# Cross-attention and a 4-bit feed-forward layer on eight cores: output weights in four transfers, the order of work on every engine laid out anew, two steps of the feed-forward moved

### What is the reference?

```python
def _layernorm(x, axis=-1, eps=1e-05):
    m = jnp.mean(x, axis=axis, keepdims=True)
    v = jnp.var(x, axis=axis, keepdims=True)
    return (x - m) / jnp.sqrt(v + eps)
...
        q = (x @ Wq).reshape(b, n, N_HEADS, HEAD_DIM)
        k, v = jnp.split(ctx @ Wkv, 2, axis=-1)
        k = k.reshape(b, ctx_n, N_HEADS, HEAD_DIM)
        v = v.reshape(b, ctx_n, N_HEADS, HEAD_DIM)
        q = apply_axial_rope(q, pos_map)
        k = apply_axial_rope(k, ctx_pos_map)
        scale = 1.0 / np.sqrt(HEAD_DIM).astype(np.float32)
        logits = jnp.einsum('bqhd,bkhd->bhqk', q, k) * scale
        w = jax.nn.softmax(logits, axis=-1)
        attn = jnp.einsum('bhqk,bkhd->bqhd', w, v)
        attn = attn.reshape(b, n, N_HEADS * HEAD_DIM)
        return attn @ Wout + bout
...
        w_gu = _dequant_fp4(gate_up_packed, gate_up_scales, GROUP_SIZE)
        w_down = _dequant_fp4(down_packed, down_scales, GROUP_SIZE)
        gate_up = jnp.einsum('bsh,oh->bso', x, w_gu)
        gate, up = (gate_up[..., :I], gate_up[..., I:])
        h = jax.nn.silu(gate) * up
        y = jnp.einsum('bsi,hi->bsh', h, w_down)
        rms = jnp.sqrt(jnp.mean(y * y, axis=-1, keepdims=True) + EPS)
        return y / rms
    x = x + _L0_xattn_ref(_layernorm(x, axis=-1), ctx_1024, fside_BxSx2_0, fside_BxSx2_0, L0_xattn_Wq, L0_xattn_Wkv, L0_xattn_Wout, L0_xattn_bout)
    x = x + _L0_ffn_ref(_layernorm(x, axis=-1), L0_ffn_gate_up_packed, L0_ffn_gate_up_scales, L0_ffn_down_packed, L0_ffn_down_scales)
    return x
```

### Which lines change?

The output weights (`Wout`) are loaded by four transfers of 256 KB, each with a semaphore of its own, instead of one of 1 MB. The lists of calls of SyncE, GpSimd, ScalarE, VectorE and TensorE in the attention part are in another order; the calls are the same. In the feed-forward rounds, normalising a tile of the next chunk moves from step 7 to step 2, its transpose, high part and low part move from steps 2, 3 and 4 of rounds 7 to 10 to step 5 of rounds 6 to 9, and the low part of the last slice of `h` is computed by VectorE instead of GpSimd. The diff below has the first part of the lists of SyncE, GpSimd and TensorE and all of the rounds; the rest of those lists and those of ScalarE and VectorE are left out.

```diff
@@ -43,6 +43,7 @@
 LAG = 21
 BANKS = 3
 TINY = 1e-20
+LAST_LOW_AT = 7
 SQUARE_AFTER, ADD_AFTER = 1, 5
 RATIO_ROWS = (KI - 1) * DIM // 64
 
@@ -117,7 +118,7 @@
                for k in range(KD)]
     V_PARTS = [(sem.wv_loaded[k], tmp.wkv[:, k:k + 1, DIM:2 * DIM], c.wkv[0][:, k:k + 1, DIM:2 * DIM],
                 c.wkv[1][:, k:k + 1, DIM:2 * DIM]) for k in range(KC)]
-    O_PARTS = [(sem.wo_loaded, tmp.wo[:, k:k + 1, :], c.wo[0][:, k:k + 1, :], c.wo[1][:, k:k + 1, :])
+    O_PARTS = [(sem.wo_loaded[k], tmp.wo[:, k:k + 1, :], c.wo[0][:, k:k + 1, :], c.wo[1][:, k:k + 1, :])
...
@@ -270,104 +271,107 @@
                 sp.dma_start(tmp.wkv[:, k, DIM:2 * DIM], A_wkv[k * P:(k + 1) * P, DIM:2 * DIM]).then_inc(
                     sem.wv_loaded[k], 16)
 
-            def load_out_weights():
-                sp.dma_start(tmp.wo[:, :, :], A_wo.rearrange("(k p) n -> p k n", p=P)).then_inc(sem.wo_loaded, 16)
+            def load_out_weights(k):
+                sp.dma_start(tmp.wo[:, k, :], A_wo[k * P:(k + 1) * P]).then_inc(sem.wo_loaded[k], 16)
 
             def load_bias():
                 sp.dma_start(c.bout[:, :], A_bout.rearrange("(a n) -> a n", a=1).broadcast_to([P, DIM])).then_inc(
                     sem.bout_loaded, 16)
 
+            load_x(0)
             load_positions()
-            load_x(0)
+            load_ctx(0)
+            load_query_weights(0)
             load_key_weights(0)
-            load_ctx(0)
             load_key_weights(1)
-            load_query_weights(0)
             load_query_weights(1)
             load_query_weights(2)
             load_query_weights(3)
             load_value_weights(0)
+            load_x(2)
+            load_x(1)
+            load_value_weights(1)
             load_gate_up_scales()
-            load_x(2)
             load_ctx(1)
-            load_x(1)
+            load_out_weights(0)
+            load_out_weights(1)
+            load_ratios()
+            load_out_weights(2)
+            load_piece(0)
             load_x(3)
-            load_value_weights(1)
             spread_ones(1)
-            spread_ones(0)
-            load_piece(0)
-            load_out_weights()
-            spread_ones(2)
-            load_bias()
-            load_x(4)
             spread_k_high(0)
             spread_k_low(0)
             spread_q_high(0)
             spread_q_low(0)
+            load_out_weights(3)
             load_ctx(3)
+            load_bias()
             load_ctx(2)
+            spread_ones(0)
+            load_x(4)
+            load_x(5)
             spread_q_high(1)
             spread_q_low(1)
-            spread_shift(0, 0)
             spread_k_high(1)
             spread_k_low(1)
-            load_ctx(4)
-            load_x(5)
+            spread_shift(0, 0)
             spread_shift(0, 1)
+            spread_q_high(2)
+            spread_shift(1, 0)
+            spread_k_high(2)
+            spread_k_low(2)
+            spread_q_low(2)
             load_piece(2)
             load_piece(1)
-            spread_q_high(2)
-            spread_q_low(2)
-            spread_k_high(2)
-            spread_k_low(2)
-            spread_shift(1, 0)
             spread_shift(1, 1)
+            spread_ones(2)
...
@@ -452,61 +456,61 @@
 
                 pool.memset(tmp.lower[:, :], 1.0).then_inc(sem.lower_set, 1)
 
+            set_ones()
+            set_values()
+            ctx_lo(0)
             constants()
             rstd(0)
-            ctx_lo(0)
+            value_weight_low(0)
             rope_add_k(0)
-            value_weight_low(0)
+            value_weight_low(1)
             rope_add_q(0)
             rstd(1)
-            value_weight_low(1)
-            set_values()
+            rstd(2)
             ctx_lo(1)
-            set_ones()
             out_weight_low(0)
+            rope_add_q(1)
+            rope_add_k(1)
+            rstd(3)
             out_weight_low(1)
-            rope_add_q(1)
             out_weight_low(2)
             out_weight_low(3)
-            rope_add_k(1)
-            rstd(2)
-            rstd(3)
-            add_bias(0)
-            add_bias(1)
-            add_bias(2)
             ctx_lo(2)
             rope_add_q(2)
+            add_bias(0)
             rope_add_k(2)
+            rope_add_q(3)
+            add_bias(1)
             ctx_lo(3)
-            rope_add_q(3)
+            rstd(4)
+            add_bias(2)
             attn_lo(0)
             rope_add_k(3)
-            rstd(4)
+            add_bias(3)
             ctx_lo(4)
-            rstd(5)
+            add_bias(4)
             rope_add_q(4)
             attn_lo(1)
             rope_add_k(4)
-            add_bias(3)
+            rstd(5)
             ctx_lo(5)
...
@@ -1356,175 +1360,175 @@
 
 
 
+            keep_busy(16)
             x_transpose(0)
-            keep_busy(16)
             k_project(0)
             q_project(0, 0)
             q_project(0, 1)
             k_transpose(0)
             keep_busy(20)
+            keep_busy(9)
             q_transpose(0)
-            keep_busy(9)
+            v_project(0)
+            x_transpose(1)
             keep_busy(12)
-            x_transpose(1)
-            v_project(0)
             q_project(1, 0)
             q_project(1, 1)
             k_project(1)
             scores(0, 0)
             q_transpose(1)
+            scores(0, 1)
             keep_busy(6)
-            scores(0, 1)
-            keep_busy(13)
             shift_turn(0, 0)
             k_transpose(1)
             scores(0, 2)
+            keep_busy(13)
+            scores(0, 3)
             x_transpose(2)
             v_project(1)
-            scores(0, 3)
+            shift_turn(0, 1)
+            q_project(2)
+            scores(1, 0)
             turned(0, 0)
-            q_project(2)
-            shift_turn(0, 1)
-            values(0, 0)
+            k_project(2)
             turned(0, 1)
-            scores(1, 0)
-            k_project(2)
             scores(1, 1)
             q_transpose(2)
-            turned(0, 2)
+            values(0, 0)
             values(0, 1)
             values(0, 2)
             values(0, 3)
+            shift_turn(1, 0)
             k_transpose(2)
+            turned(0, 2)
+            x_transpose(3)
+            scores(1, 2)
             turned(0, 3)
-            shift_turn(1, 0)
-            x_transpose(3)
+            q_project(3, 0)
+            q_project(3, 1)
             values_half(0, 1)
-            scores(1, 2)
+            scores(1, 3)
+            turned(1, 0)
             v_project(2)
-            q_project(3, 0)
-            scores(1, 3)
-            q_project(3, 1)
             shift_turn(1, 1)
+            turned(1, 1)
             k_project(3)
             scores(2, 0)
-            turned(1, 0)
             q_transpose(3)
+            values_half(1, 0)
+            turned(1, 2)
             scores(2, 1)
-            turned(1, 1)
+            k_transpose(3)
             out_project(0, 0)
             shift_turn(2, 0)
-            k_transpose(3)
...
@@ -1746,7 +1750,7 @@
     def pool_round(self, pool, m, i):
         prev, cur, more = self.stages(m)
         for x, s, g, down in self.steps(m, i):
-            if s is not None and s % 2 == 1 and g == KD - 1:
+            if s is not None and s % 2 == 1 and g == KD - 1 and self.parts(s)[0:2] != (self.chunks - 1, KI - 1):
                 self.h_low(pool, *self.parts(s)[0:2])
             tile = self.tile_after(m, i, x, SQUARE_AFTER)
             if tile and cur:
@@ -1818,8 +1822,8 @@
                     self.act_scale(act, *self.parts(s), g)
             if x == 6 and (cur or i == 0) and (m, i) > (0, 0):
                 self.h_high(act, *self.parts(self.stream(m, i, 0) - 2)[0:2])
-            if x == 3 and more and i >= KI - CHUNK:
-                self.norm.high(act, m + 1, (m + 1) % 2, i - (KI - CHUNK))
+            if x == 5 and more and KI - CHUNK - 1 <= i < KI - 1:
+                self.norm.high(act, m + 1, (m + 1) % 2, i - (KI - CHUNK - 1))
             tile = self.tile_after(m, i, x, SQUARE_AFTER)
             if tile:
                 self.square(act, *tile)
@@ -1874,14 +1878,16 @@
                     self.dve_scale(dve, *self.parts(s), g)
             if down and down[1] < KI - 1:
                 self.rescale(dve, *down)
+            if not cur and i == 0 and x == LAST_LOW_AT:
+                self.h_low(dve, self.chunks - 1, KI - 1)
             tile = self.tile_after(m, i, x, ADD_AFTER)
             if tile:
                 self.residual(dve, *tile)
-            if x == 4 and more and i >= KI - CHUNK:
-                self.norm.low(dve, m + 1, (m + 1) % 2, i - (KI - CHUNK))
+            if x == 5 and more and KI - CHUNK - 1 <= i < KI - 1:
+                self.norm.low(dve, m + 1, (m + 1) % 2, i - (KI - CHUNK - 1))
             if x == 2 and more and i == 5:
                 self.norm.mean_variance(dve, m + 1)
-            if x == 7 and more and KI - CHUNK - 1 <= i < KI - 1:
+            if x == 2 and more and KI - CHUNK - 1 <= i < KI - 1:
```

(145 more changed lines are left out.)

357 lines of the change are left out of this document (164 added, 193 removed).

### What did one profiled run look like?

How to read it: one execution, slowest core, us unless ns; L and a number is a source line. 1 busy time by engine, 2 the same in 40 slices (tenths; PEclk the granted TensorE clock), 3 DMA queues, 4 the chain that set the end, 5 groups by cost and what they waited for, 6 DMA issues and landing times.

```text
span 312.3 us, 5717 instructions; the slowest of 8 cores (305.7 to 312.3 us)
## 1 busy us (share of the span) xinstructions
PE 288.1 (92%) x2068; PEld 226.5 (73%) x2068; DVE 248.5 (80%) x426; ACT 193.3 (62%) x317; POOL 98.9 (32%) x112
## 2 busy tenths in 40 slices
PE   0997897999999999999989999999899999999983
PEld 0895775777787767877767778887778778888852
DVE  5763588669989999999998648979988497776784
ACT  4524055424674537544567998777667897878754
POOL 2197464006070413646010232233111351313130
PEclk9999699579999999999999999999999999999998
DMA  5999235602545242432503920000000030000003
GB/s 132 329 260 197 75 136 141 167 21 63 175 125 173 57 137 88 124 136 74 172 4 55 243 83 2 0 0 2 2 0 2 0 135 0 2 0 0 3 0 134
DMA packets 16492, 26.96 MB, mean 86 GB/s; under 512 B 2960, under 2 KB 5072, under 8 KB 16464
## 3 DMA queue, kind: packets, MB, share of 16 engines
q1 hardware_dynamic: 16464, 26.59, 29.0%
HBM read 11.52 MB, written 2.12 MB: 44 GB/s over the span
## 4 chain that ended last, share of the span: by engine, by line
PE 71%; DVE 7%; DMA 6%; issue 4%; SPq 4%; POOL 4%; ACT 3%; POOLq 0%; ACTq 0%; DVEq 0%
PE scores L1910 8%; PE scores L1912 8%; PE misc_b L1227 7%; PE turned L1938 6%; PE turned L1321 5%; PE av_ps L1339 5%; PE misc_a L1227 5%; PE scores L1299 5%; PE misc_c L1227 4%; PE misc_a L1910 4%; PE misc_a L1912 4%; PE misc_b L1938 3%; DMA wq_raw<-in_L_xattn_Wq 3%; PE av_ps L1938 2%; SPq L167 2%
## 5 line engine op out<-in xcount | busy, mean ns | idle before, releaser
L1765 ACT ACTIVATE scores<-scores,gu_scale_columns 128x512 f32<-128x512 f32 x75 | 48.9, 661 | 18.4 <-PE scores L1912 18.4
L1731 POOL TENSOR_TENSOR h<-gated,h 128x512 fp32r<-128x512 f32 x22 | 28.4, 1289 | 88.4 <-ACT h L1788 88.4
L1910 PE MATMUL scores<-zT,w_gu 128*128 128x512 f32 x120 | 47.8, 399 | 0.4 <-DVE scores L1835 0.4
L909 DVE TENSOR_REDUCE shift<-scores 128x8 f32<-128x1024 f32 x32 | 39.0, 1218 | 10.3 <-PE scores L1299 10.0
L1912 PE MATMUL scores<-zT,w_gu 128*128 128x512 f32 x120 | 46.9, 391 | 0.0
L588 ACT ACTIVATE et<-turned 128x1024 f32<-128x1024 f32 x32 | 32.6, 1018 | 16.2 <-PE turned L1321 13.2
L1854 DVE TENSOR_TENSOR turned<-turned,ratio 128x512 f32<-128x512 f32 x40 | 27.6, 694 | 4.8 <-PE turned L1938 4.7
L1910 PEld LDWEIGHTS scores<-zT,w_gu 128*128 128x128 f32 x120 | 22.5, 188 | 8.4 <-DVE scores L1835 1.2
L1765 ACT ACTIVATE misc_a<-misc_a,gu_scale_columns 128x512 f32<-128x512 f32 x35 | 23.2, 662 | 8.1 <-PE misc_a L1912 8.1
L1227 PE MATMUL misc_a<-wkv,cT 128*128 128x512 f32 x96 | 27.5, 424 | 0.0
L1299 PE MATMUL scores<-kstack,qstack 48*128 48x128 f32 x256 | 21.8, 291 | 4.3 <-DMA qstack<-qT 3.5
(11 more groups left out here) (145 smaller groups left out, 585.3 us busy)
## 6 DMA issues: line engine op xcount, KB each, us to landing
kstack<-kT SPq DMA_DIRECT2D x48, 128.0 KB, 2.8
qstack<-qT SPq DMA_DIRECT2D x48, 128.0 KB, 2.8
ratio<-down_ratios SPq DMA_DIRECT2D x5, 512.0 KB, 10.6
x_all<-in_x SPq DMA_DIRECT2D x8, 256.0 KB, 5.8
out<-x_all SPq DMA_DIRECT2D x8, 256.0 KB, 2.1
packed<-in_L_ffn_gate_up_packed SPq DMA_DIRECT2D x5, 256.0 KB, 4.2
wkv_raw<-in_L_xattn_Wkv SPq DMA_DIRECT2D x4, 256.0 KB, 7.0
ctx<-in_ctx SPq DMA_DIRECT2D x8, 128.0 KB, 4.2
```

Of the source, the lines that this page charges most:

```text
L909: dve.tensor_reduce(b.shift[n % 2][:, d // 2, :, 4 * (d % 2):4 * (d % 2) + 4], by_half(S).rearrange("p b (i k) -> p b i k", k=P), AX.X, AL ...
L1731: engine.tensor_tensor(b.h[1][i % RING][:, :], b.gated[i % RING][:, :], b.h[0][i % RING][:, :].bitcast(F32), ALU.subtract).then_inc(sem.hl ...
L1765: act.activation(self.bank(s), self.bank(s), ACT.Copy, scale=self.scale(s, g)).then_inc(self.sem.act_scaled, 1)
L1910: self.nc.tensor.matmul(self.bank(s), w.gu[:, g, column:column + P], zT[1][:, g, :], start=(g == 0), stop=False, skip_group_check=True)
```

### How long did it take before?

| what | value |
|---|---|
| time, median of 3 runs | 314.02 us (310.93 to 314.04) |
| the profiled execution's own time | 314.11 us |
| its span, slowest core (core 0) | 312.3 us |
| spans of the eight cores | 305.7 to 312.3 us |
| mean granted TensorE clock, core 0 | 0.962 |
| mean granted TensorE clock, core 2 (span 305.7 us) | 0.989 |
| TensorE matmul busy | 288.1 us (92%) |
| VectorE busy | 248.5 us (80%) |
| ScalarE busy | 193.3 us (62%) |
| GpSimd busy | 98.9 us (32%) |

### Faster or slower?

The edit saved 3.2% of the run time.

The changed kernel took 303.17 us (median of 4 runs, 302.34 to 305.27), the kernel before 313.34 us (median of 4, 310.93 to 314.04; one execution more than in the table of before). The ratio is 0.9676, with a 95% interval of 0.9633 to 0.9720: 3.2% faster, 10.2 us. All ratios here leave out executions that ran in a slower state of the chip, while the medians are of all executions. The profiled execution took 302.34 us, and its slowest core, core 1, spans 300.6 us where core 0 of before spanned 312.3 us.

What follows compares the result with a forecast made beforehand. The prediction took TensorE, busy for 92% of the span, to bound the kernel. It summed 314.0 - 4 - 0.5 - 0.5 = 309.0 us, rounded up to 309.5 us, with a range of 304.5 to 315.0 us.

Steps and rivals of the forecast that it cites:

- The first spread: Ahead of the first scores: q's spread lands sooner, saving 1 to 2 us; GpSimd's later identity can cost as much; counted nothing.
- The slow stretch at 30 to 40 us: Early attention, TensorE's clock at 30 to 40 us: the slow stretch probably stays; no gain counted.
- The stretch at 50 to 70 us: Attention: with TensorE given work while GpSimd adds the bias, the slow clock stretch vanishes on most cores; 4 us.
- The feed-forward part: Feed-forward rounds: earlier transposes remove about 0.9 us of TensorE's waits for kr; 0.5 us entered in the sum.
- The end: Kernel end: TensorE waited 1.1 us for GpSimd's h; computing it on VectorE saves about 0.5 us.
- new waits among the reordered lists: Whole kernel: allowance for waits caused by the new order of calls; the sum of 309.0 us rounded up to 309.5.

### Why was the prediction right in direction and too small?

**The main cause.** The kernel is faster mainly because less is queued on the DMA engines ahead of the first spread of k and q. SyncE, which issues the transfers, does not begin that spread earlier in the changed kernel (at 18.8 us on the median core, before at 17.9 us). Before, its transfers took 5.2 to 7.9 us to land (medians of the cores) behind the output weights, the bias and an x tile; after the change they took 2.9 to 3.3 us, and the spread was complete 3.1 us earlier. TensorE had stood idle for 3.3 to 5.4 us ahead of the first scores, and its granted clock then fell to the 1.2 GHz level for 6.8 to 13.7 us, on all eight cores, often with more such stretches later. With only the bias, the x tile and two small transfers of ones moved behind the spread in the kernel before, the time was 0.974 of before, and the median span of the cores fell from 310.1 to 303.95 us. The whole change gave 0.9676 and 298.65 us. With the bias, the x tile, one transfer of ones and the last quarter of the output weights put back ahead of the spread in the changed kernel, the median span rose by 7.0 us (5.1 us on the average over the executions). The Trainium skill, "DMA: Bandwidth & Descriptors", section "Queues, rings and completion order", says that descriptors are consumed in ring order on each engine; the landing times agree with that.

**The first spread was counted as nothing.** The prediction saw that it took 6.77 us behind the 1 MB load, gave it 1 to 2 us, and set against it that GpSimd makes the identity matrix later. That step failed, and it is the largest one. The first scores came 3.1 us earlier, and the clock stretch behind them went with the wait. The identity cost little: TensorE's first instruction started at 6.4 to 8.0 us (before 7.4 to 7.9 us), and its first projection at 11.4 to 12.6 us instead of 11.0 to 12.1 us. The spread began 0.9 us later on the median core; whether that is due to the identity stays open.

**The slow stretch at 30 to 40 us "probably stays".** In the profiled execution it went on seven of eight cores. It was the answer to the idling whose end the prediction had just counted as nothing: with 32 more transposes issued in that wait, and the spread as late as before, no core fell to half clock there. So the wait and the clock had been treated as two terms, where the first sets off the second. The rule is not strict: core 1 of the changed kernel waited only 0.35 us ahead of the first scores and 0.36 and 0.30 us soon behind them, and still had 6.8 us at half clock from 33.2 us on, while core 7, with waits of 0.17 and 0.54 us there, kept full clock. Why is not known.

**The stretch at 50 to 70 us goes, for 4 us.** It went, as forecast. But it was put down to the row maxima held up by the additions of the bias, read from one core. Core 0 of before did wait for the row maxima just then,

```profile
53.45 1.11 PE L1321 MATMUL turned<-qstack,kstack 50*128 50x128 f32 x8 [1.61 <-DMA qstack<-rows]
```

but alone among the cores; five others had 3.4 us at half clock from 68 to 70 us on without such a wait. With the additions left in place and TensorE given 32 more transposes in the first wait, all eight cores kept full clock up to 140 us, and the way from first scores to last values was 4.5 us shorter. So the term came out near its 4 us in part by luck: what it was hung on held for one core, and what removed it was the missing first wait. A half-clock stretch can follow a wait for row maxima on a core that had no wait ahead of the first scores, as the last section shows; what moving the additions alone is worth was not tried. The comparison of two cores of before was sound: core 0 had 13.7 us more at half clock than core 2, and a span 6.6 us longer. From first scores to last values the median core got 5.3 us shorter. The Trainium skill, "TensorE: Matmul & The Clock Gate", section "What's actually happening", calls the throttled state the default that activity releases; the kernel with the wait filled by transposes agrees.

**The feed-forward part, 0.5 us.** The prediction took one wait row of 0.9 us for the next tiles' transposes (the buffer `kr`), and then put 0.5 us of it into its sum. The view of waits had a second such row, for the other buffer,

```profile
PE misc_c L1622 <- DVE qr L1611: 0.9, 2, 0.5
```

1.8 us together; and TensorE was busy for 23.20 of the 25 us from 210 us on. The new rounds alone removed 2.0 us from the last values to the last down product; the change as a whole 2.9 us. The mechanism was right, and the term was too small by a factor of four to six.

**The end, 0.5 us.** The low part of the last slice of `h` on VectorE instead of GpSimd was to save 0.5 us. Measured 0.2 us. The timeline of the changed kernel (core 1) shows where the rest stayed:

```profile
290.46 1.28 DVE L1858 TENSOR_TENSOR turned<-turned,ratio 128x512 f32<-128x512 f32 x2
290.58 0.63 ACT L1792 ACTIVATE h<-gated 128x512 fp32r<-128x512 f32 x1 [1.14 <-DVE gated L1848]
...
291.66 0.68 DVE L1735 TENSOR_TENSOR h<-gated,h 128x512 fp32r<-128x512 f32 x1
...
292.39 0.96 PE L1944 MATMUL turned<-w_last,h 128*128 128x512 f32 x3 [0.87 <-DVE h L1735]
```

VectorE takes 0.68 us where GpSimd took 1.26 us, but the high part of `h` is ready at 291.21 us and VectorE is busy with two rescalings until 291.7 us. GpSimd had started within 0.1 us of it in the kernel before (core 0).

Forecast were 4.5 us, measured 10.2 us. The rounding up for "new waits among the reordered lists" had no row behind it either. With the moved transfers and the new rounds, but with the old lists of the compute engines and the output weights in one transfer, the median span was 2.1 us above the changed kernel's (1.2 us on the average over the executions). So the new lists and the four transfers together were worth 1 to 2 us in the other direction.

### What carries over to other kernels?

When TensorE waits for a DMA, look at what the queue holds ahead of that DMA, and not at its size alone. Move loads that nobody needs yet behind the urgent ones, even if they are asked for a few microseconds later. A wait of TensorE of several microseconds is priced with what its clock does afterwards: here 3.3 to 5.4 us of idling were followed by 6.8 to 20.5 us at half clock within the first 140 us, and by none in the profiled execution of the kernel where the idling was filled. On eight cores the time is that of the unluckiest one, so a fix counts fully only when the last core has it. Profiles are best compared by phases over all cores, and the cores' spans over all executions, since a single execution can be a lucky one.

### What did the runs show of the hardware that was not expected?

- The clock falls in places where TensorE's waits are short, too. Every profiled kernel with the old attention lists had stretches of 3.4 to 10.2 us at half clock that began at about 150 to 160 us, on some cores; none of the three profiled with the new lists had any there. Core 3 of the kernel with only the bias, the x tile and the ones moved behind the first spread:

```profile
140.00:150.00 10.00, 8.97 (x115) 6.54 (x108) 9.73 (x17) 7.36 (x12) 1.27 (x1) 1.00 0.33 95
150.00:160.00 10.00, 10.00 (x85) 7.02 (x83) 7.64 (x14) 4.68 (x8) 0.00 (x0) 0.83 0.09 23
```

  TensorE was busy for 8.97 of 10 us, and the clock then fell, at 150.5 us; the longest single wait was 0.6 us. The changed kernel's core 0 was busy for 9.83 us in that stretch and kept 1.00. That the new lists' shorter waits are the cause is argued from this, and no run isolates it.
- The same wait can bring the clock down on one core and not on the next. In the kernel with only the bias, the x tile and the ones moved, core 1 did not wait ahead of its first scores, but 1.22 us for the first row maxima, and its clock was at half from 42.1 us on for 3.4 us. Core 2 waited 1.19 us at the same place and kept full clock. Twelve products of the same shape behind the wait took 4.58 us on core 1 and 3.02 us on core 2:

```profile
40.43 0.66 PE L1321 MATMUL turned<-qstack,kstack 50*128 50x128 f32 x8 [1.22 <-DMA qstack<-rows]
41.02 4.58 PE L1227 MATMUL misc_c<-wq,xT 128*128 128x512 f32 x12
...
41.38 0.66 PE L1321 MATMUL turned<-qstack,kstack 50*128 50x128 f32 x8 [1.19 <-DMA qstack<-rows]
41.97 3.02 PE L1227 MATMUL misc_c<-wq,xT 128*128 128x512 f32 x12
```

- An early half-clock stretch is not paid in full. In the kernel before, 32 more transposes of the identity in TensorE's first long wait took 13.2 us of half clock off the average core, which would be 6.6 us of TensorE, and the way from first scores to last values got 4.5 us shorter. Where TensorE runs ahead it waits for others instead: all eight cores of that kernel then waited 0.5 to 1.2 us for a spread of k at 47 to 49 us, which no core of before did.
